# Recurrence: where the load of one half tile stands in the store of the other

## The chip, the core and the metric

One core of one Trainium2 chip runs the whole program. The metric is device time in microseconds (us) of one execution. The kernel before takes 4917.37 us, the median of 3 runs (4916.5 to 4919.73).

## The reference, cut to what matters

```
x = x + conv_ref(layernorm_over_channels(x), ...)        # linear attention over 128x128 positions, 16 images
t = to_tokens(x)                                         # (16, 16384, 128)
Wx = batchnorm(layernorm(t) viewed as (64, 2048, 128) @ W.T) * gamma + beta
def step(yt, wx_t):                                      # runs along the sequence
    yt = sigmoid(wx_t + yt @ V.T)
    return yt, yt
t = t + ys                                               # output, back in (16, 128, 128, 128), float32
```

x is called x1 once the attention has been added. All data is float32.

## The kernel before, in words

The first part of the program (about the first 3750 us) computes the attention, x1, the layernorm scale r of each token and the batchnorm sums. It leaves x1 in two scratch tensors in HBM (`x1_s`, one for each half of the columns) and r in `r_s`. The change does not touch it.

The second part is the recurrence. The 16 images of 16384 tokens are cut into segments of 1024 tokens, which gives 256 columns that run side by side: half c=0 holds images 0 to 7, half c=1 images 8 to 15, 128 columns each. A segment is walked in NB=16 blocks of T=64 steps. A block has NG=16 groups of GS=4 steps. A run of 8 groups ahead of block 0 (WARM) produces the start state. How often the sweep over the 16 blocks is run is decided from the data (`n_sweeps`), and it runs once here.

For each group and half: VectorE widens r into PSUM (L473) and multiplies it with the x1 tile into `th_t` (L487); TensorE multiplies `th_t` with WzT (L411) and, step by step, the last y with VT into the same bank (L429); ScalarE takes the sigmoid (L452); GpSimd adds y back into the x1 tile in place (L536) and counts `slot_free[c]` up. VectorE works up to two groups ahead. In TensorE's order the WzT products of group g+1 stand between the VT products of group g, so a late tile of x1 stops the group before its first use.

A tile `x1_t[c][p]` is 128 partitions x 128 columns x 64 steps, 4 MiB, and there are two for each half (p=0, 1). Half c=1 is walked half a block out of step: its tile changes in the middle of a block. When all 64 steps of a tile have been added, it is the output: `store` waits for `slot_free`, then issues eight DMAs of 512 KiB, one for each image (L351), each of 2048 rows of 256 bytes. Then `reload` waits until those eight have landed (`out_st`, L354, with the wait put down to `settle`, L221) and issues one DMA of 4 MiB that brings the tile's next block from scratch (`load_x1`, L319).

All of these DMAs are issued by SyncE (SP) in one written order, into one hardware queue (q1). In the loop over blocks that order is: store of half 1 (`late_block`), reload of half 1, store of half 0 (`early_block`), four small loads of r (`loads_r`, L330), reload of half 0. The last reload is that of half 1 between the store of block 14's late and early tiles; after it come the stores of half 0 (block 14), half 1 (15), half 0 (15), and the last half tile of half 1, with rows of 128 bytes.

```
def reload(c, blk, p, stored):
    sp.wait_ge(out_st[c][p], stored * 16 * (B // 2))
    settle(sp)
    load_x1(sp, c, blk, p)
```

Of the kernel before, what the change touches and what calls it, by code (L numbers as in the profile page):

```python
# [44 lines left out]
T = 64  # L45
GS = 4
NG = T // GS
# [9 lines left out]
def build(nc, x, w_qkv, w_out, b_out, g, W, V, gamma, beta, out):  # L57
    B, _, N = x.shape
    NC = N // CH
    J = N // SEG  # L60
    NB = SEG // T
# [20 lines left out]
    with ExitStack() as ctx:  # L82
        def sem(name):
            return ctx.enter_context(nc.semaphore(name))
# [49 lines left out]
        out_st = [[sem(f"out_st{c}{p}") for p in range(2)] for c in range(2)]  # L134
# [83 lines left out]
        def settle(eng):  # L218


            eng.sem_inc(settled[eng.engine], 1)  # L221
# [96 lines left out]
        def load_x1(sp, c, blk, p):  # L318
            sp.dma_start(x1_t[c][p][:], x1_s[c][bass.ds(blk, 1)].rearrange("o c s t -> (o c) s t")).then_inc(x1_in[c][p], 16)  # L319
# [7 lines left out]
        def scan_dma(sp):  # L327
            def load_r(blk, p):
                for i in range(C // Q):
                    sp.dma_start(r_t[p][i * Q:(i + 1) * Q], r_s[bass.ds(blk, 1)].rearrange("o q i t -> (o q) i t")).then_inc(r_in[p], 16)  # L330

            sp.wait_ge(bn_done, 1)
            load_r(NB - 1, 1)
            sweeps = sp.value_load(n_sweeps[0:1, 0:1], min_val=1, max_val=J)
            with sp.Fori(0, sweeps) as w:
                start, turns = w * SWEEP + WARM, w * (NB // 2)

                def loads_r(blk, p, used):
                    if used is not None:
                        for c in range(2):  # L340
                            sp.wait_ge(th_ok[c], used)
                            settle(sp)
                    load_r(blk, p)

                def store(c, p, until, lo, hi, n):

                    sp.wait_ge(slot_free[c], w * SWEEP + RING + until)
                    settle(sp)
                    src = x1_t[c][p][:].rearrange("c (b j) t -> c b j t", j=J)
                    for b in range(B // 2):  # L350
                        sp.dma_start(out_v[:, c * (B // 2) + b, :, bass.ds(n, hi - lo)], src[:, b, :, lo:hi]).then_inc(out_st[c][p], 16)  # L351

                def reload(c, blk, p, stored):
                    sp.wait_ge(out_st[c][p], stored * 16 * (B // 2))  # L354
                    settle(sp)
                    load_x1(sp, c, blk, p)

                def late_block(k, p):

                    store(1, p, k * NG + NG // 2, 0, T, k * T - T // 2)  # L360

                def early_block(k, p):
                    store(0, p, k * NG + NG, 0, T, k * T)

                late_stored = w * (NB // 2 + 1)
                loads_r(0, 0, None)
                load_x1(sp, 0, 0, 0)
                loads_r(1, 1, w * SWEEP + WARM)
                load_x1(sp, 0, 1, 1)
                load_x1(sp, 1, 1, 1)  # L370
                store(1, 0, NG // 2, T // 2, T, 0)
                reload(1, 2, 0, late_stored + 1)
                early_block(0, 0)
                loads_r(2, 0, start + NG)
                reload(0, 2, 0, turns + 1)
                with sp.Fori(0, NB // 2 - 2) as k:
                    late_block(2 * k + 1, 1)
                    reload(1, 2 * k + 3, 1, turns + k + 1)
                    early_block(2 * k + 1, 1)
                    loads_r(2 * k + 3, 1, start + (2 * k + 2) * NG)  # L380
                    reload(0, 2 * k + 3, 1, turns + k + 1)
                    late_block(2 * k + 2, 0)
                    reload(1, 2 * k + 4, 0, late_stored + k + 2)
                    early_block(2 * k + 2, 0)
                    loads_r(2 * k + 4, 0, start + (2 * k + 3) * NG)
                    reload(0, 2 * k + 4, 0, turns + k + 2)
                late_block(NB - 3, 1)
                reload(1, NB - 1, 1, turns + NB // 2 - 1)
                early_block(NB - 3, 1)
                loads_r(NB - 1, 1, start + (NB - 2) * NG)  # L390
                reload(0, NB - 1, 1, turns + NB // 2 - 1)
                late_block(NB - 2, 0)
                reload(1, 0, 0, late_stored + NB // 2)
                early_block(NB - 2, 0)
                late_block(NB - 1, 1)
                early_block(NB - 1, 1)
                store(1, 0, NB * NG, 0, T // 2, SEG - T // 2)
                for p in range(2):
                    sp.wait_ge(out_st[0][p], (turns + NB // 2) * 16 * (B // 2))
                    settle(sp)  # L400
                    sp.wait_ge(out_st[1][p], ((late_stored + NB // 2 + 1) if p == 0 else (turns + NB // 2)) * 16 * (B // 2))
                    settle(sp)
# [147 lines left out]
        def _(sp):  # L550
# [75 lines left out]
            load_x1(sp, 1, 0, 0)  # L626
            sp.wait_ge(r_st, COLS // Q * 16)
            scan_dma(sp)


# [599 lines left out]
```

## Time and profile before

| | |
|---|---|
| median of the runs | 4917.37 us |
| the profiled execution's own time | 4918.55 us |
| span of the profiled execution, first to last instruction | 4916.7 us |
| 34 loads of 4 MiB, issue to landing (median) | 12.7 us |
| 248 store pieces of 512 KiB, issue to landing (median) | 8.5 us |
| mean granted TensorE clock, share of full speed | 0.987 |

The profile's times count from the first instruction. The recurrence's first load is issued at 3757.09 us, its first store at 3866.24 us. PE is TensorE, DVE VectorE, ACT ScalarE, POOL GpSimd. SPq rows are DMA issues by SyncE's sequencer: the time of such a row is how long the issue took, and the transfer itself goes on behind it. Idle time of an engine counts only where something waits for it.

### The profile page before, as it was taken

The numbers are of one execution on the slowest core, as the hardware profiler recorded it, in microseconds if no ns is written. First come the engines' busy times: TensorE is split into PE (matmuls) and PEld (weight loads), VectorE is DVE, ScalarE is ACT, GpSimd is POOL, SyncE is SP. The second block draws the span as 40 slices with busy tenths as digits, with TensorE's granted clock in tenths as the row PEclk, the third lists the DMA queues.
The fourth block names the chain that finished last, engine by engine and source line by source line (L and its number), as shares of the span: only waits on it lengthen the run. The fifth ranks groups of instructions, "written<-read, shape, count | busy, mean of one in ns | idle before, by whom it ended". The sixth has DMA issues, their size and how long they took to land. (4 is left out here: it accounts for less than half of the span.)

```text
span 4916.7 us, 147191 instructions
## 1 busy us (share of the span) xinstructions
PE 4703.6 (96%) x38254; PEld 4414.4 (90%) x38254; DVE 4236.2 (86%) x13980; ACT 3904.6 (79%) x10332; POOL 3784.7 (77%) x5129
## 2 busy tenths in 40 slices
PE   7899999999999999999999999999987999999996
PEld 6799999999999999999999999999976999999995
DVE  7899999999999999999999999999966788777774
ACT  5688888888888888888888888888865777777674
POOL 5688888888888888888888888888864677777774
PEclk9999999999999999999999999999998999999998
DMA  2255555555555555555555555555558699999999
GB/s 58 90 151 147 151 145 147 148 146 150 146 150 145 147 146 150 145 148 146 146 150 146 149 146 147 146 150 148 149 137 239 201 246 256 257 245 263 260 252 205
DMA packets 1849192, 822.43 MB, mean 167 GB/s; under 512 B 1251680, under 2 KB 1776864, under 8 KB 1844576
## 3 DMA queue, kind: packets, MB, share of 16 engines
q1 hardware_dynamic: 1844704, 818.82, 63.4%
q14 instruction: 215, 1.76, 0.1%
q10 hardware_dynamic: 4224, 1.05, 0.1%
q8 instruction: 49, 0.80, 0.1%
HBM read 415.96 MB, written 269.48 MB: 139 GB/s over the span
## 5 line engine op out<-in xcount | busy, mean ns | idle before, releaser
L536 POOL TENSOR_TENSOR x_t<-x_t,y 128x512 f32<-128x512 f32 x512 | 774.0, 1536 | 341.4 <-ACT y L452 341.4
L452 ACT ACTIVATE y<-bank,zbias 128x128 f32<-128x128 f32 x2112 | 776.8, 368 | 302.1 <-PE bank L429 125.4
L411 PE MATMUL bank<-th_t,WzT 128*128 128x128 f32 x4224 | 831.9, 280 | 72.4 <-DVE th_t L487 72.3
L429 PE MATMUL bank<-y,VT 128*128 128x128 f32 x4216 | 885.6, 292 | 0.7 <-ACT y L452 0.6
L706 PEld LDWEIGHTS bank<-WqT,xh 128*128 128x128 f32 x4096 | 538.1, 192 | 245.3 <-issue 245.3
L487 DVE TENSOR_TENSOR th_t<-x_t,bank 128x512 f32<-128x512 f32 x528 | 543.5, 1030 | 217.1 <-PE bank L411 121.7
L411 PEld LDWEIGHTS bank<-th_t,WzT 128*128 128x128 f32 x4224 | 653.9, 196 | 77.9 <-DVE th_t L487 51.2
L855 ACT ACTIVATE onT<-bank,orstd 128x128 f32<-128x128 f32 x1920 | 548.8, 369 | 136.8 <-POOL orstd L947 136.5
L429 PEld LDWEIGHTS bank<-y,VT 128*128 128x128 f32 x4216 | 638.1, 191 | 9.8 <-ACT y L452 2.0
L837 ACT ACTIVATE thT<-bank,srstd 128x128 f32<-128x128 f32 x1920 | 548.8, 369 | 82.0 <-POOL srstd L928 51.8
L969 POOL TENSOR_TENSOR rstd<-veps,minus_half 128x4 f32<-128x4 f32 x512 | 531.3, 1038 | 76.4 <-POOL veps L965 1.9
L933 POOL TENSOR_TENSOR qhT<-qs,q_inv 128x512 f32<-128x512 f32 x512 | 537.7, 1050 | 62.2 <-DVE q_inv L1152 62.0
L928 POOL TENSOR_TENSOR srstd<-veps,minus_half 128x4 f32<-128x4 f32 x480 | 498.3, 1038 | 83.5 <-POOL veps L923 83.4
L682 PE MATMUL bank<-xhT,ekT 128*128 128x129 f32 x4096 | 541.5, 274 | 0.0
L706 PE MATMUL bank<-WqT,xh 128*128 128x128 f32 x4096 | 539.9, 275 | 0.0
L947 POOL TENSOR_TENSOR orstd<-veps,minus_half 128x4 f32<-128x4 f32 x480 | 483.7, 1008 | 71.2 <-POOL veps L943 3.1
L954 POOL TENSOR_TENSOR xhT<-xTs,rstd 128x512 f32<-128x512 f32 x512 | 533.1, 1041 | 0.2
L696 PE MATMUL bank<-xh,WkT 128*128 128x512 f32 x1024 | 525.2, 595 | 0.0
L729 PE MATMUL bank<-thT 128*128 128x129 f32 x3840 | 510.4, 275 | 2.9 <-ACT thT L837 2.2
L669 PE MATMUL bank<-MT,qin 128*128 128x128 f32 x3840 | 507.6, 275 | 3.6 <-ACT onT L855 3.6
L827 ACT ACTIVATE sq<-bank 128x512 f32<-128x512 f32 x480 | 286.7, 597 | 281.1 <-PE bank L669 281.1
L682 PEld LDWEIGHTS bank<-xhT,ekT 128*128 128x128 f32 x4096 | 497.7, 191 | 0.0
(147 smaller groups left out, 11450.5 us busy)
## 6 DMA issues: line engine op xcount, KB each, us to landing
x_t<-x_scratch SPq DMA_DIRECT2D x34, 4096.0 KB, 12.7
xin<-in_x SPq DMA_DIRECT2D x512, 256.0 KB, 2.9
qin<-q_image SPq DMA_DIRECT2D x512, 256.0 KB, 2.7
x2in<-in_x SPq DMA_DIRECT2D x512, 256.0 KB, 2.9
out<-x_t SPq DMA_DIRECT2D x248, 512.0 KB, 8.5
x_scratch<-x1o SPq DMA_DIRECT2D x768, 128.0 KB, 2.1
x_scratch<-x1o SPq DMA_DIRECT2D x512, 64.0 KB, 1.8
r_t<-r_scratch SPq DMA_DIRECT2D x68, 64.0 KB, 2.0
```

What stands on the lines that cost most here:

```text
L411: i = pe.matmul(z_b[c][g % 2][:, u * CC:(u + 1) * CC], WzT[:], th_t[c][:, g % 2, u, :], start=(u == 0), stop=False, skip_group_check=True)
L429: pe.matmul(z_b[c][g % 2][:, u * CC:(u + 1) * CC], VT[:], last, start=False, stop=(u == GS - 1), skip_group_check=True).then_inc(pre_ps[c], 1)
L452: act.activation(y[c][:, g % RING, u, :], z_b[c][g % 2][:, u * CC:(u + 1) * CC], ACT.Sigmoid, bias=zbias[:]).then_inc(y_sb[c], 1)
L487: dve.tensor_tensor(th_t[c][:, g % 2], x1_t[c][tile][:, :, h * GS:(h + 1) * GS].rearrange("p q u -> p u q"), r_b[c][g % 2][:].rearrange("p ...
L536: pool.tensor_tensor(dst, dst, y[c][:, g % RING, :, :].rearrange("p u q -> p q u"), ALU.add).then_inc(slot_free[c], 1)
L682: i = pe.matmul(G, ekT[:, S.slot(4, 2), tile(t)], xhT[:, S.slot(4, 4), t, :], start=False, stop=False, skip_group_check=True)
L706: i = pe.matmul(q_b[:, tile(t)], xh[:, S.slot(2, 2), tile(t)], WqT[:], start=True, stop=True)
L837: i = act.activation(thT[:, p, t, 0:C], x1T_b[:, t * C:(t + 1) * C], ACT.Copy, scale=srstd[:, p, t:t + 1])
L855: i = act.activation(onT[:, p, t * C:(t + 1) * C], o_b[:, t * C:(t + 1) * C], ACT.Copy, scale=orstd[:, p, t:t + 1])
L933: pool.tensor_tensor(qhT[:, S.slot(4, 2), :].rearrange("q (h d) -> q h d", d=DH), qs[:, S.slot(4, 4), :].rearrange("q (h d) -> q h d", d=D ...
L954: pool.tensor_tensor(xhT[:, S.slot(1, 4), :, 0:C], xTs[:, p, :].rearrange("n (t c) -> n t c", c=C), rstd[:, p, :].unsqueeze(2).to_broadcas ...
L969: pool.tensor_tensor(rstd[:, p, :], veps[:, 0, :], minus_half[:], ALU.pow).then_inc(x_rstd, 1)
```

## The change

The reload of a half tile no longer follows the store of the same half. It stands in the next store, that of the other half, between its second and its third piece. Each `reload` keeps its own wait for the landing of the store that it follows. The order becomes: two pieces of half 1's store, reload of half 0, six pieces; two pieces of half 0's store, reload of half 1, six pieces, the four loads of r. Number and size of all DMAs stay as they were.

```
-                def store(c, p, until, lo, hi, n):
+                def store(c, p, until, lo, hi, n, between=None):
 
                     sp.wait_ge(slot_free[c], w * SWEEP + RING + until)
                     settle(sp)
                     src = x1_t[c][p][:].rearrange("c (b j) t -> c b j t", j=J)
                     for b in range(B // 2):
+                        if b == 2 and between is not None:
+                            reload(*between)
                         sp.dma_start(out_v[:, c * (B // 2) + b, :, bass.ds(n, hi - lo)], src[:, b, :, lo:hi]).then_inc(out_st[c][p], 16)
...
                 store(1, 0, NG // 2, T // 2, T, 0)
-                reload(1, 2, 0, late_stored + 1)
-                early_block(0, 0)
+                early_block(0, 0, (1, 2, 0, late_stored + 1))
                 loads_r(2, 0, start + NG)
-                reload(0, 2, 0, turns + 1)
                 with sp.Fori(0, NB // 2 - 2) as k:
-                    late_block(2 * k + 1, 1)
-                    reload(1, 2 * k + 3, 1, turns + k + 1)
-                    early_block(2 * k + 1, 1)
+                    late_block(2 * k + 1, 1, (0, 2 * k + 2, 0, turns + k + 1))
+                    early_block(2 * k + 1, 1, (1, 2 * k + 3, 1, turns + k + 1))
                     loads_r(2 * k + 3, 1, start + (2 * k + 2) * NG)
-                    reload(0, 2 * k + 3, 1, turns + k + 1)
...
-                late_block(NB - 2, 0)
-                reload(1, 0, 0, late_stored + NB // 2)
-                early_block(NB - 2, 0)
-                late_block(NB - 1, 1)
-                early_block(NB - 1, 1)
+                late_block(NB - 2, 0, (0, NB - 1, 1, last))
+                early_block(NB - 2, 0, (1, 0, 0, late_stored + NB // 2))
+                late_block(NB - 1, 1, None)
+                early_block(NB - 1, 1, None)
```

SyncE in the loop over blocks, from the last store piece of half 1 to the first pieces of half 0. `out_st11` is the landing of half 1's store in tile 1, `slot_free0` the adds of half 0. Before:

```order
L351 DMA out<-x_t 2048x1x64
L354 ISA
L319 ISA [waits out_st11]
L319 DMA x_t<-x_scratch 128x8192
L347 ISA
L351 REGISTER_ALU [waits slot_free0]
L351 DMA out<-x_t 2048x1x64
L351 ISA
L351 DMA out<-x_t 2048x1x64
L351 ISA
L351 DMA out<-x_t 2048x1x64
```

The same place now:

```order
L359 DMA out<-x_t 2048x1x64
L353 ISA
L359 REGISTER_ALU [waits slot_free0]
L359 DMA out<-x_t 2048x1x64
L359 ISA
L359 DMA out<-x_t 2048x1x64
L319 ISA [waits out_st11]
L319 DMA x_t<-x_scratch 128x8192
L359 ISA
L359 DMA out<-x_t 2048x1x64
```

The wait for the landing and the load have moved behind the wait for half 0's adds and two of its pieces.

SyncE at the end of half 0's store in the loop. `out_st01` is the landing of half 0's store. Before:

```order
L351 DMA out<-x_t 2048x1x64
L341 ISA
L330 ISA [waits th_ok0,th_ok1]
L330 DMA r_t<-r_scratch 32x512 x4
L319 DMA x_t<-x_scratch 128x8192 [waits out_st01]
L347 ISA
L351 ISA [waits slot_free1]
L351 DMA out<-x_t 2048x1x64
L351 ISA
L351 DMA out<-x_t 2048x1x64
```

And now:

```order
L359 DMA out<-x_t 2048x1x64
L341 ISA
L330 ISA [waits th_ok0,th_ok1]
L330 DMA r_t<-r_scratch 32x512 x4
L353 ISA
L359 ISA [waits slot_free1]
L359 DMA out<-x_t 2048x1x64
L359 ISA
L359 DMA out<-x_t 2048x1x64
L319 DMA x_t<-x_scratch 128x8192 [waits out_st01]
```

The loads of r stay at the end of the store; the big load has gone behind `slot_free1` and two pieces of half 1.

## Rows read from the trace of the kernel before

**Rows 1.** The page: chain that ended last, shares of the span by line.
```profile
SPq L351 12%; DMA out<-x_t 4%; PE bank L429 2%; PE bank L411 2%; ACTq L300 0%; DMA x_t<-x_scratch 0%; SPq L319 0%; DVE th_t L487 0%; DVE bank L473 0%; DMA r_scratch<-rT 0%; POOL x_t L536 0%; POOLq L82 0%; ACT rT L903 0%; DMA r_t<-r_scratch 0%; ACT y L452 0%
```

**Rows 2.** Waits of SyncE in the recurrence: us in total, times, longest us.
```profile
SPq L221 <- DMA out<-x_t: 94.6, 27, 6.2
SPq L221 <- POOL x_t L536: 77.6, 6, 48.0
```

**Rows 3.** The same, of 3970 to 4010 us and of 4800 to 4917 us.
```profile
SPq L221 <- POOL x_t L536: 2.9, 1, 2.9
...
SPq L221 <- POOL x_t L536: 1.9, 1, 1.9
```

**Rows 4.** SyncE's timeline, start of the recurrence: start us, issue us, what, times.
```profile
3895.04 17.17 SPq L351 DMA_DIRECT2D out<-x_t  x8
...
3927.61 19.11 SPq L351 DMA_DIRECT2D out<-x_t  x8
...
3988.79 25.88 SPq L351 DMA_DIRECT2D out<-x_t  x8
4021.04 0.37 SPq L319 DMA_DIRECT2D x_t<-x_scratch  x1
```

**Rows 5.** SyncE's timeline: the load issues of one block in the middle.
```profile
4118.84 0.36 SPq L319 DMA_DIRECT2D x_t<-x_scratch  x1
...
4154.67 0.37 SPq L319 DMA_DIRECT2D x_t<-x_scratch  x1
...
4185.68 0.36 SPq L319 DMA_DIRECT2D x_t<-x_scratch  x1
```

**Rows 6.** The chain: last piece of half 1's store to landing; last load to landing.
```profile
4145.49 8.96 DMA out<-x_t
...
4823.56 14.09 DMA x_t<-x_scratch
```

**Rows 7.** The page, DMA issues: count, KB each, us to landing (median).
```profile
x_t<-x_scratch SPq DMA_DIRECT2D x34, 4096.0 KB, 12.7
```

**Rows 8.** Half microseconds behind half 1's store; last two columns DMA share, GB/s.
```profile
4152.00:4152.50 0.50, 0.50 (x7) 0.50 (x6) 0.50 (x2) 0.37 (x2) 0.50 (x1) 1.00 0.38 51
...
4153.50:4154.00 0.50, 0.50 (x7) 0.50 (x5) 0.50 (x1) 0.37 (x2) 0.42 (x1) 1.00 0.03 3
4154.00:4154.50 0.50, 0.50 (x7) 0.50 (x5) 0.50 (x2) 0.34 (x1) 0.50 (x1) 1.00 0.00 0
...
4155.00:4155.50 0.50, 0.50 (x7) 0.50 (x5) 0.50 (x2) 0.37 (x1) 0.50 (x2) 1.00 0.00 0
4155.50:4156.00 0.50, 0.50 (x7) 0.50 (x6) 0.50 (x2) 0.37 (x1) 0.50 (x1) 1.00 3.06 786
```

**Rows 9.** The same behind half 0's store and its loads of r.
```profile
4118.00:4118.50 0.50, 0.50 (x6) 0.50 (x5) 0.49 (x1) 0.42 (x2) 0.41 (x1) 1.00 1.28 294
4118.50:4119.00 0.50, 0.50 (x7) 0.50 (x6) 0.00 (x0) 0.37 (x2) 0.00 (x0) 1.00 0.58 160
4119.00:4119.50 0.50, 0.50 (x7) 0.50 (x6) 0.47 (x1) 0.42 (x2) 0.34 (x1) 1.00 0.58 139
```

**Rows 10.** Stretches in the stores of half 0 (first two) and of half 1.
```profile
4101.00:4104.00 3.00, 3.00 (x27) 2.94 (x26) 2.40 (x5) 2.31 (x7) 2.20 (x2) 1.00 1.21 271
4104.00:4117.00 13.00, 13.00 (x112) 13.00 (x112) 11.36 (x15) 10.11 (x28) 10.71 (x8) 1.00 1.04 215
...
4134.00:4152.00 18.00, 18.00 (x152) 17.76 (x151) 16.11 (x21) 13.79 (x38) 14.33 (x10) 1.00 1.36 192
```

**Rows 11.** VectorE's and GpSimd's timelines around a load's landing.
```profile
4198.58 1.03 DVE L487 TENSOR_TENSOR th_t<-x_t,bank 128x512 f32<-128x512 f32 x1 [5.17 <-DMA x_t<-x_scratch]
...
4205.66 3.04 POOL L536 TENSOR_TENSOR x_t<-x_t,y 128x512 f32<-128x512 f32 x2 [4.79 <-ACT y L452]
```

**Rows 12.** Behind the last load: TensorE's granted clock is the third number from the end.
```profile
4838.00:4843.00 5.00, 4.26 (x23) 4.26 (x24) 4.36 (x6) 1.57 (x5) 0.00 (x0) 0.66 1.05 217
4843.00:4850.00 7.00, 7.00 (x62) 7.00 (x61) 6.23 (x8) 5.45 (x16) 5.92 (x4) 1.00 1.04 214
```

More of the change, by code:

```diff
@@ L343, in loads_r, with reload @@
                     load_r(blk, p)
-                def store(c, p, until, lo, hi, n):
+                def reload(c, blk, p, stored):
+                    sp.wait_ge(out_st[c][p], stored * 16 * (B // 2))
+                    settle(sp)
+                    load_x1(sp, c, blk, p)
+                def store(c, p, until, lo, hi, n, between=None):
                     sp.wait_ge(slot_free[c], w * SWEEP + RING + until)
@@ L350, in store, with late_block, early_block @@
                     for b in range(B // 2):
+                        if b == 2 and between is not None:
+                            reload(*between)
                         sp.dma_start(out_v[:, c * (B // 2) + b, :, bass.ds(n, hi - lo)], src[:, b, :, lo:hi]).then_inc(out_st[c][p], 16)
[L353 to L363, printed above, removed]
+                def late_block(k, p, between):
+                    store(1, p, k * NG + NG // 2, 0, T, k * T - T // 2, between)
+                def early_block(k, p, between):
+                    store(0, p, k * NG + NG, 0, T, k * T, between)
                 late_stored = w * (NB // 2 + 1)
@@ L370, in scan_dma @@
                 load_x1(sp, 1, 1, 1)
+                last = turns + NB // 2 - 1
                 store(1, 0, NG // 2, T // 2, T, 0)
-                reload(1, 2, 0, late_stored + 1)
-                early_block(0, 0)
+                early_block(0, 0, (1, 2, 0, late_stored + 1))
                 loads_r(2, 0, start + NG)
-                reload(0, 2, 0, turns + 1)
                 with sp.Fori(0, NB // 2 - 2) as k:
-                    late_block(2 * k + 1, 1)
-                    reload(1, 2 * k + 3, 1, turns + k + 1)
-                    early_block(2 * k + 1, 1)
+                    late_block(2 * k + 1, 1, (0, 2 * k + 2, 0, turns + k + 1))
+                    early_block(2 * k + 1, 1, (1, 2 * k + 3, 1, turns + k + 1))
                     loads_r(2 * k + 3, 1, start + (2 * k + 2) * NG)
-                    reload(0, 2 * k + 3, 1, turns + k + 1)
-                    late_block(2 * k + 2, 0)
-                    reload(1, 2 * k + 4, 0, late_stored + k + 2)
-                    early_block(2 * k + 2, 0)
+                    late_block(2 * k + 2, 0, (0, 2 * k + 3, 1, turns + k + 1))
+                    early_block(2 * k + 2, 0, (1, 2 * k + 4, 0, late_stored + k + 2))
                     loads_r(2 * k + 4, 0, start + (2 * k + 3) * NG)
[L386 to L389, printed above, removed]
+                late_block(NB - 3, 1, (0, NB - 2, 0, last))
+                early_block(NB - 3, 1, (1, NB - 1, 1, last))
                 loads_r(NB - 1, 1, start + (NB - 2) * NG)
-                reload(0, NB - 1, 1, turns + NB // 2 - 1)
-                late_block(NB - 2, 0)
-                reload(1, 0, 0, late_stored + NB // 2)
-                early_block(NB - 2, 0)
-                late_block(NB - 1, 1)
-                early_block(NB - 1, 1)
+                late_block(NB - 2, 0, (0, NB - 1, 1, last))
+                early_block(NB - 2, 0, (1, 0, 0, late_stored + NB // 2))
+                late_block(NB - 1, 1, None)
+                early_block(NB - 1, 1, None)
                 store(1, 0, NB * NG, 0, T // 2, SEG - T // 2)
```

## Prediction

> **What bounds it now.** I read the chain of waits first. Its largest part is SyncE issuing store pieces and those pieces landing, 12% and 4% of the span [rows 1]: the end is set by the DMA queue of the recurrence, not by an engine. Then SyncE's own waits: 27 times it waits for a store to land, and 6 times for GpSimd's adds [rows 2]. The last wait for adds before the end is the 2.9 us ahead of the store at 3988.79; after it there is only one, of 1.9 us, in the last 117 us [rows 3, 4]. So from 3988.79 to about 4823 the queue runs at its own pace, and compute follows it. The two paces: while SyncE still waited for adds, stores of the same half were issued 3988.79 - 3927.61 = 61.2 us apart [rows 4], which is compute's block; in the middle a block takes 4185.68 - 4118.84 = 66.8 us [rows 5]. 5.6 us a block is what a faster queue can win at most.
>
> **The hole.** Behind each store SyncE waits until it has landed and only then issues the load. The last piece of half 1 lands at 4145.49 + 8.96 = 4154.45, the load is issued at 4154.67 [rows 5, 6], and data flows again from the window at 4155.5 [rows 8]. The last packets end between 4153.5 and 4154.0 (I take 4153.7; first data at 4155.6): 1.9 us in which no DMA engine moves anything, with landing to issue to first data on the path. Behind half 0's store the four loads of r fill the hole: two half microseconds at 0.58 instead of 1.28 [rows 9], of which I count 0.3 us as lost.
>
> **Term 1, holes filled.** With two pieces of the other half queued ahead of the load, the rings hold 512 KiB twice when the wait ends. A piece of half 0 takes 2.3 us and one of half 1 2.8: the half blocks are 4154.67 - 4118.84 = 35.8 and 4185.68 - 4154.67 = 31.0 us [rows 5]; each has a load of 11.3 (12.7 from issue to landing [rows 7] less about 1.0 until data flows and 0.4 behind it); less the hole of 1.9, half 1 leaves 22.6 for eight pieces; less 0.3 and about 1.2 for r, half 0 leaves 18.2. From the last store's end to the load's first data passes 1.9 us, and two pieces last 4.6 or 5.6. The hole is covered with 2.7 us to spare, if SyncE gets both pieces in before the landing: the issue of the last piece began 8.96 us before its landing, some three pieces ahead, so two more fit. The queue's block becomes 66.8 - 1.9 - 0.3 = 64.6 us, still above compute's 61.2. Between 4021.04 and 4823.56, counting both, there are 13 holes behind half 1 and 12 behind half 0 (one load issue each, like those of [rows 5]): 13 x 1.9 + 12 x 0.3 = **-28.3 us**.
>
> **Term 2, a later start.** A load can no longer run while SyncE waits for adds, since it stands behind that wait. Before, load and store overlapped the waits in the first blocks. Now the store at 3927.61 [rows 4] opens an unbroken run: data from about 3928.6, then a half of 33.9 (store and load, hole gone), one of 30.7, one of 33.9: at 4027.1 the queue has done what before was done 1.0 us ahead of the load issued at 4021.04, at 4020.0. **+7.1 us**.
>
> **Term 3, the end.** Before, nothing stood between the store of half 1 (block 14) and the last load, issued at 4823.56. Now two pieces of half 0 do: 2 x 2.3 = **+4.6 us**. From that load's landing at 4837.65 [rows 6] to the end the path goes through compute (the 1.9 us wait for adds, [rows 3]) and then the last two stores, 79.05 us; these stay. The DMA work ahead of the next-to-last store is two pieces less than before, so nothing new becomes late.
>
> **Term 4, the cold clock.** After the last load VectorE had waited long, and TensorE's granted clock is 0.66 from 4838 to 4843, between its levels of 1.2 and 2.4 GHz, and 1.00 behind [rows 12]. Some 4 us ran at half speed: 1.9 us. Loads now land 32.6 and 32.0 us apart (six pieces, two of the other half, a load) instead of 35.8 and 31.0, so the waits shrink from about 5 [rows 11] to about 2 us, and I count **-1.9 us**. Elsewhere the clock is off the path.
>
> Waits, semaphore increments and the extra loop instructions cost some 0.3 us a half block on SyncE, behind a queue that is some 5 us ahead: 0.
>
> Sum: -28.3 + 7.1 + 4.6 - 1.9 = **-18.5 us**. The profiled execution took 4918.55 (span 4916.7), 1.2 us above the median of the three runs; the difference goes on the median: 4917.4 - 18.5 = **4898.9 us**.
>
> **Both ends of term 1.** What a hole costs is the least certain price. If one DMA engine is always the last, its idle 1.9 us is the gain. If the stragglers change, each engine gains its own idle time: the share is already 0.38 in the window at 4152.0 [rows 8], so 3.3 us behind half 1 and 0.6 behind half 0. At the other end a hole may bring nothing, because writes fall behind by as much. I take the low measured value, since the share of 0.03 in the window at 4153.5 is what one engine of sixteen alone shows in its last packets.
>
> The Trainium skill ("DMA: Bandwidth & Descriptors", Anatomy of one DMA) gives a fixed cost of about 2.0 us for each DMA, most of it the write receipt ahead of the semaphore. By that figure alone an estimate would be 25 holes x 2.0 = 50 us in place of 28.3. The hole of 1.9 us agrees with it behind half 1; behind half 0 the trace disagrees, since the loads of r work in it.
>
> **Rivals.**
> *A, more than the hole.* Engines no longer wait for one another: 13 x 3.3 + 12 x 0.6 = 50 us; the run from 3928.6 shortens too (halves of 32.5, 30.4, 32.5, so term 2 is +4.0): -50 + 4 + 4.6 - 1.9 = -43, 4874 us. The block would be 62.9, still above 61.2. For: the share falls 1.5 us before the last packet. Against: probably the same engine is last each time, and it then sets the pace. The skill's 2.0 us for every DMA gives almost the same time.
> *B, slower: HBM writes take the hole back.* The first 3 us of half 0's store behind its load run at 271 GB/s, later 215; half 1's runs at 192 [rows 10]. If stores are limited by something that drains while no stores run, then pieces get slower as the pause goes, and only terms 2 and 3 are left: +11.7, 4929 us. It is on the slower side once less than 40% of the holes comes back, that is once a piece of half 1 takes over about 2.95 us. For: the burst. Against: the load's 11.3 us of rest remain, the hole adds 1.9 to them.
> *C, the loads wait for compute.* Each load now stands behind `slot_free` of the other half, and those adds wait for the load before it. A load landed at 4198.4 frees the adds of the block before at 4205.66 + 1.5 = 4207.2, 8.8 us later [rows 11]; the queue needs them six pieces of half 1 behind the load, 16.9 us less the landing and the issue, about 15. Some 6 us are spare. If they go in part of the halves, say 0.5 us lost in each of 25: -6, 4911 us. The same comes out if two pieces are too few to cover the wait.
> *D, nothing happens*, because the second piece cannot be queued until late; then the load is late by as much. The trace has the sequencer some three pieces ahead; 3%, with C.
>
> **How the numbers follow.** Forecast 0.58, A 0.18, B 0.11, C with D 0.13. A measurement here can tell about 0.2%, 10 us. The forecast's own range is 4885 to 4910; with part of A and of C the range is 4874 to 4913, and B and the outer part of A are left out. Faster: nearly all of the forecast, A and a part of C, 0.77; within 0.2%: 0.13; slower: 0.10.
>
> **What would show it.** Right: no windows with DMA share 0 behind half 1's store, load issues 64 to 65 us apart per block, the second store of the recurrence still at 3895, the last load landing some 17 us earlier than 4837.65, TensorE's clock near 1.00 after it. The wait for the landing of `out<-x_t` stays but ends before the two pieces do. Wrong: store pieces that take longer (B), a block near 63 (A), SyncE waiting for GpSimd in the middle with windows of low DMA share (C), or an end that does not follow the last load by 77 us.

## The result, and the profile after

The changed kernel takes 4873.49 us (median of 4 runs, 4872.67 to 4875.58), the kernel before 4917.86 beside it: 44.4 us less, ratio 0.991, 95% interval 0.9893 to 0.9927. The forecast was 18.5 us less, 4898.9 us, with a range from 4874 to 4913. The measured time lies 0.5 us outside the range and the gain is 2.4 times the forecast: the direction was right, the size of one term was not.

The chain of waits of the changed kernel, shares of the span by engine (before, SyncE had 12% and PE 5%):

```profile
PE 11%; SPq 7%; DMA 2%; issue 1%; ACTq 0%; DVE 0%; ACT 0%; POOL 0%; POOLq 0%; DVEq 0%
```

More of the chain now goes through TensorE, since the queue has come close to compute's pace. SyncE's timeline (start us, issue us, what, times), which answers to [rows 4, 5]:

```profile
3868.30 30.63 SPq L359 DMA_DIRECT2D out<-x_t  x10
...
3929.64 1.74 SPq L359 DMA_DIRECT2D out<-x_t  x2
...
4119.85 2.93 SPq L319 DMA_DIRECT2D x_t<-x_scratch  x1
...
4152.56 1.73 SPq L319 DMA_DIRECT2D x_t<-x_scratch  x1
...
4746.39 3.36 SPq L319 DMA_DIRECT2D x_t<-x_scratch  x1
...
4779.57 1.81 SPq L319 DMA_DIRECT2D x_t<-x_scratch  x1
```

Ten blocks lie between the loads issued at 4119.85 and 4746.39: 62.65 us a block. Before, the same ten took from 4118.84 to 4787.11, 66.83 us. The forecast had 64.6. SyncE's waits, to be read against [rows 2] (us in total, times, longest):

```profile
SPq L221 <- POOL x_t L531: 71.7, 4, 49.3
SPq L221 <- DMA out<-x_t: 8.5, 15, 3.7
```

The waits for landings fell from 94.6 to 8.5 us. Windows around the end of half 1's store, where before nothing moved ([rows 8]; the last two columns are DMA share and GB/s; the share adds up the time of all packets over sixteen engines, so it passes 1 where packets of one engine overlap):

```profile
4138.00:4150.00 12.00, 12.00 (x99) 11.82 (x100) 11.32 (x15) 8.68 (x24) 8.60 (x6) 1.00 1.36 192
...
4150.00:4151.00 1.00, 1.00 (x10) 1.00 (x10) 1.00 (x2) 0.71 (x3) 1.00 (x2) 1.00 1.37 193
4151.00:4152.00 1.00, 1.00 (x10) 1.00 (x10) 0.92 (x2) 0.79 (x3) 0.86 (x1) 1.00 1.28 272
4152.00:4153.00 1.00, 1.00 (x11) 1.00 (x11) 0.46 (x1) 0.79 (x3) 0.32 (x1) 1.00 0.96 212
```

Half 1's pieces behind the load run at 192 to 193 GB/s up to the last, as before (192, [rows 10]), and half 0's first follows without a pause. But behind the loads of r a new hole has opened, of which the forecast knew nothing:

```profile
4180.00:4180.50 0.50, 0.50 (x7) 0.50 (x5) 0.50 (x2) 0.42 (x2) 0.50 (x1) 1.00 0.72 156
4180.50:4181.00 0.50, 0.50 (x7) 0.50 (x6) 0.50 (x2) 0.37 (x2) 0.50 (x2) 1.00 0.68 144
4181.00:4181.50 0.50, 0.50 (x7) 0.50 (x6) 0.50 (x2) 0.42 (x2) 0.50 (x2) 1.00 0.00 0
4181.50:4182.00 0.50, 0.50 (x6) 0.50 (x6) 0.50 (x2) 0.37 (x2) 0.50 (x1) 1.00 0.04 8
4182.00:4182.50 0.50, 0.50 (x6) 0.50 (x5) 0.50 (x1) 0.42 (x2) 0.50 (x1) 1.00 1.04 219
```

SyncE at the same place, the four loads of r and half 1's first two pieces:

```profile
4176.47 3.43 SPq L330 DMA_DIRECT2D r_t<-r_scratch  x4
4180.75 1.72 SPq L359 DMA_DIRECT2D out<-x_t  x2
```

VectorE at the last load, and TensorE's clock behind it (third number from the end), which answer to [rows 11, 12]:

```profile
4794.59 1.07 DVE L482 TENSOR_TENSOR th_t<-x_t,bank 128x512 f32<-128x512 f32 x1 [1.74 <-DMA x_t<-x_scratch]
```

```profile
4794.00:4800.00 6.00, 6.00 (x53) 6.00 (x52) 5.41 (x7) 4.65 (x14) 4.39 (x4) 1.00 1.04 219
```

VectorE waited 1.74 us and the clock stayed at 1.00. From this landing to the end of the span it is 4871.9 - 4794.6 = 77.3 us, before 4916.7 - 4837.65 = 79.05.

### The profile page after: what moved, and what is told of

It reads as the page before. It is cut to its first block and busy times, and to the rows that moved or that the text cites. A ratio compares the mean times of both kernels' runs of the same rounds, so it can differ in the third digit from the quotient of the medians.

```text
span 4871.9 us, 147190 instructions
## 1 busy us (share of the span) xinstructions
PE 4689.2 (96%) x38254; PEld 4401.2 (90%) x38254; DVE 4238.5 (87%) x13980; ACT 3898.1 (80%) x10332; POOL 3782.9 (78%) x5129
## 6 DMA issues: line engine op xcount, KB each, us to landing
x_t<-x_scratch SPq DMA_DIRECT2D x34, 4096.0 KB, 15.1
```

## The experiments

All times against the kernel before of the same comparison, and the block as in the section above (two issues of the same reload, ten blocks apart).

| kernel | median us | against before, us | ratio, 95% interval | block us |
|---|---|---|---|---|
| before | 4917.86 | | | 66.83 |
| the change | 4873.49 | -44.4 | 0.991, 0.9893 to 0.9927 | 62.65 |
| e1 half 1's reload moved | 4886.64 | -30.5 | 0.9937, 0.992 to 0.9953 | 63.55 |
| e2 half 0's reload moved | 4914.95 | -2.2 | 0.9994, 0.9984 to 1.0003 | 65.72 |
| e3 hole inside half 1's store | 4902.12 | -15.1 | 0.9968, 0.9955 to 0.998 | 64.75 |
| e4 r behind the reload | 4859.41 | -57.8 | 0.9882, 0.9866 to 0.9899 | 61.48 |
| e5 hole before the load | 4909.38 | -9.8 | 0.9981, 0.9972 to 0.9991 | 65.26 |
| e6 between first and second | 4888.62 | -30.6 | 0.9936, 0.9919 to 0.9952 | 64.02 |
| e7 between fourth and fifth | 4893.54 | -25.7 | 0.9948, 0.9931 to 0.9965 | 63.55 |
| e8 e4 and e6 together | 4871.96 | -47.2 | 0.9906, 0.989 to 0.9923 | 62.71 |
| e9 hole behind half 1's store | 4921.16 | +3.5 | 1.0007, 0.9997 to 1.0016 | 66.07 |
| e10 before, r behind the reload | 4926.44 | +8.8 | 1.0019, 1.0009 to 1.0029 | 67.21 |
| e11 two pieces of eight a store, output incomplete | 4825.26 | -92.4 | 0.9815, 0.9799 to 0.9831 | 61.13 |

**e1 and e2, the change in two parts.** e1 gives half 0's reload back its old place, e2 half 1's:

```
 # e1                                              # e2
-late_block(..., (0, ...))                        +reload(1, ...)
+late_block(..., None)                            -early_block(..., (1, ...))
 early_block(..., (1, ...))                       +early_block(..., None)
 loads_r(...)                                      loads_r(...)
+reload(0, ...)
```

> Only the reload of half 1 moves, into half 0's store; half 0's reload stays behind the loads of r. This fills the hole behind half 1's store alone. Theory F (one DMA engine sets the pace, a hole costs the 1.9 us in which nothing moves): block 66.8 - 1.9 = 64.9 us, kernel about 19 us faster than before. Theory A (a hole costs every engine its own idle time, 3.3 us): block 63.5, kernel about 35 us faster. Theory S (the stores themselves run faster when pieces of both halves stand together and no hole comes): part of the 4.1 us a block also shows as store time, and this kernel and the next one do not add up to the 44 us of the change.

> Only the reload of half 0 moves, into half 1's store; half 1's reload stays directly behind its own store, with the hole of 1.9 to 3.3 us. F: block 66.8 - 0.3 = 66.5 us, the time within 3 us of before. A: block 66.2 or a little less, 0 to 5 us faster. If the block falls by more than 1 us, the loads of r did not fill the hole behind half 0 as the rows were read.

Issues of half 0's reload in e1, ten blocks apart:

```profile
4117.26 0.36 SPq L319 DMA_DIRECT2D x_t<-x_scratch  x1
...
4752.77 0.35 SPq L319 DMA_DIRECT2D x_t<-x_scratch  x1
```

Half 1's store in e1, at the rate of before:

```profile
4133.00:4150.00 17.00, 17.00 (x144) 16.82 (x143) 14.15 (x19) 12.98 (x36) 13.02 (x10) 1.00 1.36 192
```

The block falls by 3.3 us in e1, as rival A's price had it (63.5), and by 1.1 in e2; together 4.4, against 4.2 for the whole change. So three quarters of the gain are the hole behind half 1's store, and it is worth 3.3 us, not 1.9. The kernel times do not add up (-30.5 and -2.2 against -44.4; e2's interval takes in no change at all), though the blocks nearly do. Each part alone already brings nearly all of the later start: half 1's reload issued at 4021.04 before is issued at 4026.27 in e1, at 4027.98 in e2 and at 4027.10 with both, so about 6 us are paid twice in the sum. The rest of the difference was not traced.

**e3, a hole by itself.**

```
                         if b == 2 and between is not None:
                             reload(*between)
+                        if b == 5 and drained is not None:
+                            sp.wait_ge(out_st[c][p], drained * 16 * (B // 2) + 16 * 5)
+                            settle(sp)
```

> The changed kernel with one more wait: half 1's store waits for the landing of its first five pieces before it issues the sixth, in the blocks 1 to 14, so one hole a block with store pieces on both sides and no load near it. It prices a hole by itself. F: block + 1.9 to 2.0 us, 13 to 14 holes, 25 to 28 us slower than the changed kernel (about 4900). A: + 3.3 us, 43 to 46 us slower (about 4918). If the hole costs more than its own windows show, writes restart slowly.

Windows at such a hole in e3:

```profile
4084.00:4084.50 0.50, 0.50 (x6) 0.44 (x5) 0.50 (x1) 0.50 (x2) 0.50 (x1) 1.00 1.32 187
4084.50:4085.00 0.50, 0.50 (x6) 0.50 (x6) 0.50 (x2) 0.29 (x2) 0.50 (x2) 1.00 0.55 75
4085.00:4085.50 0.50, 0.50 (x7) 0.50 (x6) 0.50 (x2) 0.42 (x2) 0.50 (x1) 1.00 0.00 0
...
4087.00:4087.50 0.50, 0.50 (x7) 0.50 (x6) 0.44 (x2) 0.42 (x2) 0.22 (x1) 1.00 0.67 142
```

Here the hole costs 64.75 - 62.65 = 2.1 us, close to theory F's 1.9 to 2.0, and 29 us in all. The share falls from 1.32 to nothing within a microsecond. Before the change it did not; these are two windows of before between those of [rows 8]:

```profile
4152.50:4153.00 0.50, 0.50 (x6) 0.50 (x6) 0.32 (x1) 0.42 (x2) 0.24 (x1) 1.00 0.08 11
4153.00:4153.50 0.50, 0.50 (x7) 0.50 (x6) 0.05 (x1) 0.37 (x2) 0.00 (x0) 1.00 0.09 12
```

For 1.5 us ahead of the hole the share is 0.38 and then 0.08 to 0.09: the full share of 1.36 [rows 10] over sixteen engines is 0.085, so about one engine still works and the rest have nothing to do.

**e5, the same hole directly before a load.** My theory after e1 to e3 was that a load that starts on an empty queue starts badly. The edit is that of e3, for two pieces, ahead of the reload:

```
+                        if b == 2 and drained is not None:
+                            sp.wait_ge(out_st[c][p], drained * 16 * (B // 2) + 16 * 2)
+                            settle(sp)
                         if b == 2 and between is not None:
                             reload(*between)
```

> The changed kernel with one more wait in half 1's store of blocks 1 to 14: for the landing of its first two pieces, directly before the load of half 0. e3 had the same wait with store pieces behind it: + 2.1 us a block. G (a load that starts from an empty queue starts on the sixteen engines one after another, over 1.3 us, and this comes on top of the 1.9 us; new theory, from the 4.1 us a block that the change gave): + 3.2 to 3.5 us a block, 42 to 47 us slower than the changed kernel (about 4918). F (every hole costs the same wherever it is): + 2.1 us, 27 to 29 us slower (about 4902).

```profile
4129.00:4129.50 0.50, 0.50 (x6) 0.50 (x6) 0.18 (x1) 0.37 (x2) 0.12 (x1) 1.00 0.08 9
...
4131.00:4131.50 0.50, 0.50 (x6) 0.50 (x6) 0.50 (x2) 0.37 (x2) 0.50 (x2) 1.00 2.55 655
```

The block grows by 2.6 us and the kernel is 34.6 us slower than the changed one: more than F's 2.1 and less than G's 3.2, so neither expectation was met. The start of a load on an empty queue is worth about 0.5 us, so G falls as the explanation of the missing microsecond.

**e9, the hole behind half 1's store with no load directly behind it.** Half 0's store waits first:

```
+                    if c == 0 and between is not None:
+                        sp.wait_ge(out_st[1][between[2]], between[3] * 16 * (B // 2))
+                        settle(sp)
                     for b in range(B // 2):
```

> The changed kernel with half 0's store waiting for the landing of half 1's whole store before its first piece, in all blocks: the hole stands where it stood before the change, but with store pieces behind it in place of the load. Mid-store it cost 2.1 us (e3), directly before the load 2.55 (e5), behind half 1's store with the load behind it 3.3 (e1 against before). If the last us belongs to the end of half 1's store (one engine ends late there), this hole costs 2.9 to 3.3 us a block, 38 to 45 us over the changed kernel. If it belongs to the order of before (a load and then all eight pieces, from one drained queue to the next), 2.0 to 2.3 us, 26 to 31 us over.

```profile
4093.50:4094.00 0.50, 0.50 (x6) 0.50 (x6) 0.50 (x2) 0.37 (x2) 0.50 (x1) 1.00 1.26 178
4094.00:4094.50 0.50, 0.50 (x6) 0.50 (x5) 0.39 (x1) 0.42 (x2) 0.31 (x1) 1.00 0.27 34
4094.50:4095.00 0.50, 0.50 (x7) 0.50 (x6) 0.00 (x0) 0.37 (x2) 0.00 (x0) 1.00 0.03 4
...
4096.50:4097.00 0.50, 0.50 (x7) 0.50 (x6) 0.50 (x2) 0.33 (x1) 0.50 (x2) 1.00 0.10 23
```

3.4 us a block and 48 us in all, a little above the upper of the two expected prices; the kernel is back at the time of before (its interval takes in 1). At this place a hole costs 3.3 to 3.4 us whether a load follows (e1) or a store (e9); inside the store it costs 2.1. From the window in which the share falls under 0.4 to the one in which data flows again it is 3.5 us before the change (4152.0 to 4155.5), 2.5 to 3.0 in e9, 2.0 to 2.5 in e3 and 2.0 in e5, against prices of 3.3, 3.4, 2.1 and 2.6 us.

These are single holes. The trace's packet records show all of them: a piece ends on each of the sixteen engines with a packet of 4 bytes, so the end of each engine can be read. From the last data of any engine to the first new data it is 1.8 to 2.0 us at the holes behind half 1 before the change, 2.0 to 2.2 in e9, 2.0 to 2.2 in e3 and 1.9 to 2.2 in e5: nearly the same everywhere. From the end of the middle engine to the first new data it is 3.3 to 3.8 us before (4.1 at the last hole), 2.8 to 3.2 in e9, 2.3 to 2.7 in e3 (3.8 at one) and 2.3 to 2.5 in e5. The price follows this second length to within about 0.5 us and not the first; what the rest is was not settled.

**e6 and e7, where in the store the load stands.** `if b == 2` becomes `b == 1` and `b == 4`.

> The changed kernel with the reload one piece earlier, between the first and the second piece, in all stores. The last load and the first ones come one piece earlier: 2.3 to 5 us gained once. One piece (2.2 to 2.7 us) covers a hole of 1.9 us: F expects 2 to 5 us faster than the changed kernel, block unchanged at 62.7. G: 1.9 + 1.3 is no longer covered, the block grows by 0.5 to 1.5 us, and the kernel is 3 to 15 us slower.

> The changed kernel with the reload two pieces later, between the fourth and the fifth piece. Both theories: block unchanged at 62.7, the end 4.6 us later (term 3 doubled) and the start of the unbroken run later by about as much (term 2): 9 to 15 us slower than the changed kernel. More than that means that loads come too late for compute (rival C begins).

e6 around the issue of half 1's reload, behind the first piece of half 0:

```profile
4155.50:4156.00 0.50, 0.50 (x6) 0.50 (x5) 0.50 (x1) 0.38 (x2) 0.41 (x1) 1.00 1.27 279
...
4156.50:4157.00 0.50, 0.50 (x5) 0.44 (x5) 0.50 (x2) 0.40 (x2) 0.50 (x1) 1.00 0.46 103
4157.00:4157.50 0.50, 0.50 (x7) 0.50 (x5) 0.50 (x2) 0.37 (x1) 0.50 (x2) 1.00 0.08 18
4157.50:4158.00 0.50, 0.50 (x7) 0.50 (x6) 0.50 (x2) 0.37 (x1) 0.50 (x1) 1.00 3.54 923
```

One piece does not cover the wait: about one microsecond of the hole is left, the block is 1.4 us longer and the kernel 14 us slower than with two pieces, as G had it (0.5 to 1.5 and 3 to 15), though not by G's cause, which e5 leaves 0.5 us. F expected it to be faster. At up to 279 GB/s the piece of 512 KiB is gone in about 2 us, where the forecast had 2.3. In e7 the block grows too, by 0.9 us, and the kernel is 19 us slower, more than the 9 to 15 expected. Its waits of SyncE say why (4 times in the changed kernel):

```profile
SPq L221 <- POOL x_t L531: 117.9, 28, 48.3
```

The loads come late enough that the stores wait for compute: rival C, which did not show between the second and third piece, begins two pieces later.

**e4, e10 and e8, the loads of r.** In e4 and e8 they stand right behind the reload, in the middle of half 0's store; in e10 the order of before has them behind the reload in place of ahead of it.

```
                         if b == 2 and between is not None:
                             reload(*between)
+                            if r is not None:
+                                loads_r(*r)
```

> The changed kernel with the four loads of r behind the reload inside half 0's store instead of at its end. In the changed kernel the queue runs dry for 0.4 to 0.9 us (0.66 us a block) where the issue of the r loads (3.5 us) comes before half 1's first pieces. Both theories: block 62.7 - 0.66 = 62.0 us, 8 us faster than the changed kernel (about 4865). If compute already sets part of the pace, less than 4 us.

> The kernel before with the loads of r behind half 0's reload in place of ahead of it, so that nothing covers the hole behind half 0's store. As the forecast read the rows (r fills the hole, 0.3 us lost of 1.9): block 66.8 + 1.6 to 1.7, 20 us slower than before. By the piece times of e4 (r costs 0.65 us inside the stream, but 1.5 and 0.25 us of hole behind the store): 2.0 to 3.3 + 0.65 in place of 1.9 us, + 0.8 to 2.0 us a block, 9 to 25 us slower.

> e4 (loads of r behind the reload) and the reload between the first and the second piece together. e4's block of 61.5 us is close to compute's 61.2. F: 2 to 5 us faster than e4 (about 4856). G: the block becomes 62 or more and the kernel is slower than e4 by 2 to 10 us.

e4 at the end of half 0's store and the begin of half 1's, and the issues of one reload ten blocks apart:

```profile
4113.00:4114.00 1.00, 1.00 (x10) 1.00 (x10) 1.00 (x2) 0.79 (x3) 1.00 (x1) 1.00 1.09 223
4114.00:4115.00 1.00, 1.00 (x11) 1.00 (x11) 1.00 (x2) 0.79 (x3) 1.00 (x2) 1.00 1.12 212
```

```profile
4112.48 2.28 SPq L319 DMA_DIRECT2D x_t<-x_scratch  x1
...
4727.24 2.65 SPq L319 DMA_DIRECT2D x_t<-x_scratch  x1
```

The hole is gone and the block falls by 1.2 us, more than the 0.66 expected. A likely reason for the rest, not tested by itself, is that loads of r between other transfers also take less time than at the end, where the share was only 0.7. e4 is the fastest complete kernel here, 57.8 us under before and 13.4 under the change. e8 shows again that one piece does not cover the wait: 10.6 us slower than e4.

e10 missed both expectations. The block grew by 0.4 us only (expected 1.6, or 0.8 to 2.0), and the kernel by 8.8. Its hole behind half 0's store, now open:

```profile
4123.50:4124.00 0.50, 0.50 (x7) 0.50 (x5) 0.50 (x2) 0.37 (x1) 0.50 (x1) 1.00 0.00 0
4124.00:4124.50 0.50, 0.50 (x7) 0.50 (x6) 0.33 (x1) 0.37 (x1) 0.26 (x1) 1.00 0.00 0
4124.50:4125.00 0.50, 0.50 (x7) 0.50 (x6) 0.14 (x1) 0.37 (x2) 0.01 (x1) 1.00 2.87 786
```

It is shorter than behind half 1, with no slow end ahead of it. So the loads of r, at half share for over a microsecond, had gained almost nothing by lying in the hole: behind half 0, too, the forecast took too little as lost.

**e11, compute alone.** `for b in range(2)`, the reload at `b == 1`, and the counts of the waits to match. This kernel leaves out six of the eight pieces of every store, so its output is incomplete and its time only tells compute's pace.

> Leaves out six of the eight pieces of every store (images 2 to 7 and 10 to 15 of the output are not written; the reload stands between the two pieces left), so that the queue has 24 to 26 us of work a block less and compute alone sets the pace. Both theories: block 61.0 to 61.3 us; the recurrence's blocks then end 12 x (62.7 - 61.2) = 18 us earlier than in the changed kernel, the last two stores shrink from 77 us behind the last load to about 45: 4820 to 4830 us. If the block is below 60.9, compute was not at its own pace in the first blocks either.

```profile
4138.77 0.82 SPq L319 DMA_DIRECT2D x_t<-x_scratch  x1
...
4750.03 0.76 SPq L319 DMA_DIRECT2D x_t<-x_scratch  x1
```

61.13 us a block, as expected. It is what the best order of the queue could reach, as far as compute alone sets the pace: e4, at 61.48, is 0.35 us a block away.

## Why the prediction missed

**What bounds the kernel** held: the queue set the pace, compute's block is 61.1 us (forecast 61.2), and emptying the queue less often moved the end.

**Term 1, the step that failed.** "The last packets end between 4153.5 and 4154.0 (I take 4153.7; first data at 4155.6): 1.9 us in which no DMA engine moves anything", and the low value was taken because one engine might always be last and so set the pace. The term came to -28.3. The block fell by 4.18 us, 50 us over twelve blocks, and the thirteenth hole behind half 1 adds 3.3: some 53 us. The other way: the last landing moved by 4837.65 - 4794.59 = 43.1 us, from a start about 6 us late (term 2, below) and with two pieces more ahead of the last load (1 MiB at the 212 to 272 GB/s of the windows above, some 4.5 us), so the term measured about 53 us. Behind half 1's store the hole costs 3.3 to 3.4 us (e1, e9), close to the length over which most engines idle. That was rival A's price (chance 0.18), and its 50 us and 4874 us for the whole come close to what was measured, in part by luck: its term 1 is 3 us short, as it had only 0.6 us behind half 0, and its term 2 (4.0) is 2 us short the other way. The window with share 0.38 at 4152.0 stood in [rows 8]; I read it as an upper bound only. That the engine which is last there sets the pace anyway was shown by no row, and e1 excludes it: with the wait gone a block won 3.3 us, not 1.9, while the store's rate stayed at 192 GB/s.

Behind half 0 the forecast took 0.3 us. e2 gave 1.1 us a block although the new hole behind the loads of r (0.5 to 1 us) took part of it back, and e4 won another 1.2. By e10 the loads of r cost there nearly as much as the open hole.

The Trainium skill ("DMA: Bandwidth & Descriptors", Anatomy of one DMA) has a fixed cost of about 2.0 us for each DMA, a figure which that section fits to DMAs issued from GpSimd, while SyncE issues these. The traces agree with it for the stretch in which nothing moves, 1.8 to 2.2 us at the holes of before, e3, e5 and e9. The forecast's estimate by that figure, 50 us, comes near the measured 53 by its total only: a hole cost 3.3 us behind half 1, 2.1 inside its store (e3) and some 1 to 2 behind half 0.

**The two pieces ahead of the load** cover the wait, as forecast, but with less to spare: one piece less leaves about 1 us open (e6), and a piece is about 2 us, so the spare is about 1 us, not 2.7. It was counted from the last engine's last packet and with too slow a piece.

**"Waits, semaphore increments and the extra loop instructions ... 0"** missed something next to it: SyncE issues the four loads of r in 3.5 us and only then half 1's pieces, now with no load behind r to fill the time. The queue ran dry for 0.5 to 1 us a block; the move had taken away the cover.

**Term 2** (+7.1) came out at about 6: the load that was issued at 4021.04 before, 1.0 us behind the last packet of half 1's store, is now issued at 4027.10, and that store's last packet is at 4026.0 in the records, before at 4020.0. **Term 3** (+4.6) and **term 4** (-1.9) held: some 4.5 us for two pieces, 79.05 - 77.3 = 1.75 us at the end, with the clock at 1.00 in place of 0.66. The terms as measured, -53 + 6 + 4.5 - 1.75, give some -44 us.

**Rival B** is excluded: half 1's pieces run at 193 GB/s in the changed kernel, 192 before. **Rival C** shows clearly only in e7. **Rival D** is excluded by the windows without a pause.

**Open:** why one engine ends half 1's store late, 0.7 to 2.0 us behind the fifteenth at every one of the thirteen holes of before, when the engines end five pieces of it (e3) within 0.9 us of each other in all blocks but one. The records do not name the engine. In e9, with the load in the middle of the eight pieces, it ends only 0.1 to 0.8 us behind the fifteenth, and the hole costs as much. No experiment separated these.

## What to carry to other kernels

The price of a drained queue is read from where the DMA share starts to fall, not from where it reaches zero; with a wait for landing, every engine pays from its own last packet on. A wait of this kind is best covered by work that is queued ahead of it, here two pieces of the other half (one was too few, four too late for compute), and a short transfer at the end of a store is a poor filler and can itself be what delays the next issue. Once other work covers the wait it belongs behind the big load (e4, 13 us faster); where nothing else covers it, moving it there costs (e10, 9 us slower). Where two estimates of a hole differ by 1.4 us and it occurs 13 times, the range must carry both in full.

## What the runs showed of the hardware

The first pieces of half 0's store after a load are fast: 271 GB/s in the first 3 us, 215 later [rows 10]. In the changed kernel the window at 4151, where half 0's pieces follow half 1's with no pause, has 272, the next one 212. A pause alone does not bring the quick start: in e9, where half 0's store follows half 1's after a hole and with no load between, its first full window has 220.

```profile
4097.00:4098.00 1.00, 1.00 (x11) 1.00 (x10) 1.00 (x2) 0.78 (x3) 1.00 (x1) 1.00 1.06 220
```

What is behind the quick start was not tried.

Half 1's pieces behind a load run at 192 to 193 GB/s, half 0's, once past the quick start, at 212 to 223. Half 1's rows of 256 bytes begin 128 bytes off, since the block is shifted by half (k*T - T/2). The Trainium skill ("DMA: Bandwidth & Descriptors", How a descriptor splits into AXI transactions) says that a descriptor which does not start on a 256-byte boundary needs one more transaction; the difference in rate agrees in its sign, and no run here shifted the rows. The shift cannot be all of it: half 1's first two pieces in the changed kernel, shifted like the rest but with the loads of r ahead of them, run at 202 to 225 GB/s.

```profile
4119.00:4120.00 1.00, 1.00 (x11) 1.00 (x10) 1.00 (x2) 0.79 (x3) 1.00 (x1) 1.00 1.06 219
4120.00:4121.00 1.00, 1.00 (x11) 1.00 (x10) 0.51 (x1) 0.79 (x3) 0.41 (x1) 1.00 0.99 202
```
